# A four-layer graph network: layer 2 on stacked rows, and layer 3's attention by factors

**Profile.** One profiled execution on the slowest core, in us unless ns is written; L12 is line 12 of the kernel. 1 busy time (PEld: TensorE's weight loads), 2 busy tenths in 40 slices (PEclk: granted clock), 3 DMA queues, 4 the chain that ended last, 5 costly groups with the idle time before them and its releaser, 6 DMA issues.

```text
span 139.7 us, 1987 instructions; the slowest of 8 cores (129.9 to 139.7 us)
## 1 busy us (share of the span) xinstructions
PE 122.6 (88%) x694; PEld 105.7 (76%) x694; DVE 83.7 (60%) x247; ACT 46.8 (33%) x93; POOL 29.1 (21%) x65
## 2 busy tenths in 40 slices
PE   7789999998994499999987799999999879889672
PEld 7685688857893399986987798988887669859551
DVE  0549593798879993858689603004869933037262
ACT  0443757466576122294551000020333202000140
POOL 8474710752001720000006002000201200013000
PEclk9999999999999956999999855557999996555899
DMA  3989997000000000000000000000000010000102
GB/s 74 250 205 338 336 338 288 20 0 2 0 5 0 2 0 0 0 0 5 0 0 0 2 0 5 0 0 0 0 0 0 0 42 0 0 0 0 38 0 75
DMA packets 2933, 7.07 MB, mean 51 GB/s; under 512 B 459, under 2 KB 1483, under 8 KB 2668
## 3 DMA queue, kind: packets, MB, share of 16 engines
q1 hardware_dynamic: 2304, 6.45, 14.6%
q10 hardware_dynamic: 620, 0.51, 1.5%
HBM read 6.43 MB, written 0.52 MB: 50 GB/s over the span
## 4 chain that ended last, share of the span: by engine, by line
PE 68%; DVE 18%; ACT 6%; DMA 3%; issue 3%; POOL 1%; DVEq 0%; ACTq 0%
PE pC L582 6%; PE pC L571 4%; PE pB L306 4%; PE pB L307 3%; PE pB L308 3%; PE pD L306 3%; PE pB L327 3%; DMA x_all<-in_dram 3%; PE pA L483 2%; PE pD L307 2%; PE pD L308 2%; PE pB L375 2%; DVE st L885 2%; PE pA L306 2%; PE pB L483 2%
## 5 line engine op out<-in xcount | busy, mean ns | idle before, releaser
L327 PE MATMUL pB<-ones 128*128 128x128 f32 x84 | 16.0, 325 | 1.0 <-DVE ones L811 1.0
L327 PEld LDWEIGHTS pB<-ones 128*128 128x128 f32 x84 | 14.1, 233 | 2.0 <-DVE ones L811 1.0
L885 DVE BATCH_NORM_STATS2 st<-x_all 128x6 f32<-128x128 f32 (+1 forms) x28 | 6.7, 279 | 4.1 <-DMA x_all<-in_dram 3.9
L582 PEld LDWEIGHTS pC<-hidr,tail_s 128*128 128x128 f32 x40 | 8.8, 333 | 0.0
L582 PE MATMUL pC<-hidr,tail_s 128*128 128x12 f32 (+3 forms) x40 | 8.6, 374 | 0.0
L1639 POOL TENSOR_TENSOR ve<-mv,epsln 128x2 f32<-128x2 f32 x4 | 0.8, 193 | 36.2 <-DVE mv L890 36.2
L571 PEld LDWEIGHTS pC<-t,tail_s 128*128 128x128 f32 x40 | 6.7, 256 | 0.5 <-ACT t L1474 0.5
L571 PE MATMUL pC<-t,tail_s 128*128 128x12 f32 (+3 forms) x40 | 6.7, 310 | 0.3 <-ACT t L1474 0.3
L1648 POOL TENSOR_TENSOR ve<-mv,epsln 25x2 f32<-25x2 f32 x2 | 0.7, 362 | 28.3 <-DVE mv L890 28.3
L1005 DVE TENSOR_TENSOR nm_lo<-pA,nm_hi 128x512 fp32r<-128x512 f32 x1 | 0.7, 692 | 9.1 <-ACT nm_hi L1439 9.1
L1632 POOL TENSOR_TENSOR ve<-mv,epsln 128x2 f32<-128x2 f32 x4 | 1.7, 420 | 20.5 <-DVE mv L890 20.5
(11 more groups left out here) (418 smaller groups left out, 369.6 us busy)
## 6 DMA issues: line engine op xcount, KB each, us to landing
tail_s<-in_dram SPq DMA_DIRECT2D x1, 1749.0 KB, 17.1
raw_c<-in_dram SPq DMA_DIRECT2D x1, 1088.0 KB, 12.3
adjT_all<-in_dram SPq DMA_DIRECT2D x4, 256.0 KB, 8.3
in_s<-in_dram SPq DMA_DIRECT2D x1, 576.0 KB, 10.6
gate_s<-in_dram SPq DMA_DIRECT2D x1, 576.0 KB, 12.4
x_all<-in_dram SPq DMA_DIRECT2D x2, 256.0 KB, 6.2
out_dram<-x_all SPq DMA_DIRECT2D x4, 128.0 KB, 1.7
w_raw<-in_dram ACTq DMA_DIRECT2D x1, 256.0 KB, 5.8
```

The lines of the kernel that those rows point to most:

```text
L327: mm(o[:, 0:P], ones[:], ones[:], start=True, stop=True)
L582: i = mm(pC[:, a:a + n], v2_s[:, g, c, :], hidr[:, c, a:a + n], start=(c == 0), stop=(c == C2 - 1))
L885: i = v.bn_stats(ln_st[k][0:n, q, :], tile)
```

**Old kernel.**

| | before |
|---|---|
| time, median of 3 runs | 141.64 us (141.1 to 141.97) |
| the profiled execution's own time | 141.43 us |
| its span, slowest core (core 1) | 139.7 us, mean granted clock 0.866 |
| core 7 | 139.2 us, 0.877 |
| core 6 | 135.9 us, 0.884 |
| the other five cores | 129.9 to 130.9 us, 0.921 or 0.922 |
| busy on core 1 | PE 122.6 us, DVE 83.7, ACT 46.8, POOL 29.1 |
| chain that ended last, core 1 | PE 68%, DVE 18%, ACT 6%, DMA 3%, issue 3% |

**Reference program.**

```python
# x: (32, 256, 128), adj: (32, 256, 256); layers 0 and 1 (a GIN layer, then conv + messages + GRU) come first
GROUPS = [list(range(25)), [0..8], [0, 9..14], [6, 7, 8, 12, 13, 14], [3, 4, 5, 9, 10, 11]]
def graph_conv(x, adj, W, b):                 # symmetric normalisation of adj + I
    A = adj + eye(n); dinv = rsqrt(sum(A, -1))
    return relu((dinv[:, :, None] * A * dinv[:, None, :]) @ (x @ W) + b)
h = relu(layernorm(x))                        # layer 2: only the first 25 nodes ("joints") change
for g, idx in enumerate(GROUPS):
    hid = graph_conv(h[:, idx], adj[:, idx][:, :, idx], W1[g], b1[g])      # 128 -> 256
    out_g = graph_conv(hid, adj[:, idx][:, :, idx], W2[g], b2[g])          # 256 -> 128
    fused = fused.at[:, idx].add(softmax(fusion_w)[g] * out_g)
x = x + fused
h = relu(layernorm(x))                        # layer 3
h = h @ W_w.T + W_b
e, f = h @ a1, h @ a2
u = adj * exp(e[:, :, None] + f[:, None, :] + a_b)
x = x + (u / sum(u, 2)) @ h
```

**Modification.** Layer 2: the rows of groups 1 to 4 stand on the 128 partitions, a block of 32 for each group, and those of group 0 on 64 others. Activations are the stationary operand and weights move (256 columns). Biases enter through a matmul of five rows. The aggregation is done with the hidden rows as stationary operand, so that it comes out transposed. Both pairs' normalised adjacencies are prepared at once during pair 0. Layer 3: exp(e + f) is split into exp(e) and exp(f); the adjacency itself is the stationary operand, the values are scaled by exp(f), and exp(e) is applied at the end. The 25 joint rows of a graph get weight 0 in that sum, and their share is added by further matmuls once layer 2 is done. Two DMA loads are added (`rows_in`, `joint_in`). The order of TensorE's work changes and the `idle()` calls in it too.

The core of the diff:

```diff
-STACK = [(g, a, n) for g, nodes in enumerate(GROUPS) for a in range(2) for n in nodes]
-NS = len(STACK)
-G_START = [min(i for i, s in enumerate(STACK) if s[0] == g) for g in range(NG)]
-G_SIZE = [2 * len(nodes) for nodes in GROUPS]
+STACK = [(32 * (g - 1) + a * len(GROUPS[g]) + k, g, a, n)
+         for g in range(1, NG) for a in range(2) for k, n in enumerate(GROUPS[g])]
+JR = 64
 JP = 32 + JOINTS
+ALL_JOINTS = [(32 * a + n, 0, a, n) for a in range(2) for n in range(JOINTS)]
...
+            def hidden2_bias(p):
+                at_first(pe, p, rows_loaded, 16)
+                if p:
+                    pe.wait_ge(done["gm"], 2)
+                    pe.wait_ge(done["x4"], 1)
+                else:
+                    pe.wait_ge(done["x1"], 2 * Q)
+                    pe.wait_ge(done["x2"], 1)
+                mm(bank_stack(p)[:, 0:HID2], sel_s, b1g_r, start=True, stop=False)
+                mm(bank_joints(p)[0:JR, 0:HID2], sel_z, b1g_r, start=True, stop=False)
             def spread1(p):
+                at_first(pe, p, done["dgv"], 4)
                 pe.wait_ge(done["xj"], p + 1)
...
+                mm(pC[:, 0:P], xj[:], jm[:, p, :], start=True, stop=True)
+                mm(pC[:, P:P + JR], xj[:], nT[0:JR, 2 * p + 1, 0:JR], start=True, stop=True).then_inc(done["t1_mm"], 1)
+            def hidden2(p):
+                at_first(pe, p, loaded, 16)
+                pe.wait_ge(done["t1"], p + 1)
+                for b in range(NG - 1):
+                    r = slice(32 * b, 32 * b + 32)
+                    i = mm(bank_stack(p)[r, 0:HID2], t1[:, r], v1_s[:, b + 1, :], start=False, stop=True)
+                i.then_inc(done["hids_mm"], 1)
+                mm(bank_joints(p)[0:JR, 0:HID2], t1[:, P:P + JR], v1_s[:, 0, :], start=False, stop=True).then_inc(done["hidz_mm"], 1)
+            def spread2(p):
+                pe.wait_ge(done["hs"], p + 1)
+                mm(pC[:, 0:P], hs[:, 0:P], nT[:, 2 * p, :], start=True, stop=True).then_inc(done["us0_mm"], 1)
+                mm(bank_stack(p)[:, 0:P], hs[:, P:HID2], nT[:, 2 * p, :], start=True, stop=True).then_inc(done["us1_mm"], 1)
+                pe.wait_ge(done["hz"], p + 1)
+                for c in range(C2):
+                    i = mm(bank_joints(p)[:, c * JR:(c + 1) * JR], hz[:, c * P:(c + 1) * P], nT[0:JR, 2 * p + 1, 0:JR],
+                           start=True, stop=True)
+                i.then_inc(done["uz_mm"], 1)
+            def output2_stack(p, c):
+                if c == 0:
+                    pe.wait_ge(done["us0"], p + 1)
+                    mm(pC[:, 0:D], sel_s, b2g_r, start=True, stop=False)
+                else:
+                    pe.wait_ge(done["us1"], p + 1)
+                for b in range(NG - 1):
+                    r = slice(32 * b, 32 * b + 32)
+                    i = mm(pC[r, 0:D], us[:, c, r], v2_s[:, b + 1, c, :], start=False, stop=(c == C2 - 1))
                 if c == C2 - 1:
...
+                    i.then_inc(done["zs_mm"], 1)
+            def output2_joints(p):
+                pe.wait_ge(done["uz"], p + 1)
+                o = bank_joints(p)[0:JR, 0:D]
+                mm(o, sel_z, b2g_r, start=True, stop=False)
+                for c in range(C2):
+                    i = mm(o, uz[:, c, :], v2_s[:, 0, c, :], start=False, stop=(c == C2 - 1))
+                i.then_inc(done["zz_mm"], 1)
             def fuse(p):
...
+                pe.wait_ge(done["zrs"], p + 1)
+                mm(bank_stack(p)[0:JR, 0:D], back, zrs[:], start=True, stop=True).then_inc(done["fus_mm"], 1)
+            def joint_transpose(p):
+                pe.wait_ge(done["xc5"], p + 1)
+                nc.tensor.transpose(pC[:, 0:JR], xc5[:], ident[0:JR, 0:JR]).then_inc(done["j_tr"], 1)
+            def project_joints(p):
+                pe.wait_ge(done["jT"], p + 1)
+                mm(pC[0:JR, 0:D + 2], jT[:], w3x, start=True, stop=True).then_inc(done["jp_mm"], 1)
...
             def project3(p, g):
                 if g == 0:
                     at_first(pe, p, prep3)
                     pe.wait_ge(done["h4T"], p + 1)
...
+                for t in range(TILES):
+                    q = g * TILES + t
+                    i = mm(bankD(p)[g][:, t * (D + 2):(t + 1) * (D + 2)], h4T[:, q * P:q * P + P], w3x, start=True, stop=True)
+                i.then_inc(done["pr_mm"], 1)
+            def attend(p, g):
+                pe.wait_ge(done["hx"], 2 * p + g + 1)
+                for nt in range(TILES):
+                    for mt in range(TILES):
+                        mm(bankD(p)[g][:, nt * (D + 1):(nt + 1) * (D + 1)], adjT(p, g, mt * NODES + nt * P, P),
+                           hx[:, g * TILES + mt, :], start=(nt == 0 and mt == 0), stop=False, skip_group_check=True)
+            def attend_joints(p, g):
+                at_first(pe, p, joint_loaded, 16)
+                pe.wait_ge(done["jhx"], p + 1)
+                for nt in range(TILES):
+                    i = mm(bankD(p)[g][:, nt * (D + 1):(nt + 1) * (D + 1)], adj_j[:, p, g, nt * P:(nt + 1) * P], hxj[:],
+                           start=False, stop=True, skip_group_check=True)
+                i.then_inc(done["u3_mm"], 1)
...
             back_transposes(0)
             project_msg(1)
             conv2_even(1, 0)
-            idle()
             conv2_even(1, 1)
-            idle()
             conv2_even(1, 2)
+            hidden2_bias(0)
             distances(1, 1)
             conv2_even(1, 3)
-            idle()
+            spread1(0)
             conv2_even(1, 4)
-            idle()
-            spread1(0)
             conv2_even(1, 5)
+            hidden2(0)
             conv2_even(1, 6)
-            hidden2(0, 0)
             conv2_even(1, 7)
-            hidden2(0, 1)
+            spread2(0)
             conv2_even(1, 8)
             messages(1, 0)
+            output2_stack(0, 0)
+            output2_joints(0)
+            output2_stack(0, 1)
+            messages(1, 1)
             conv2_sum(1, 0)
-            output2(0, 0, 1, 2, 3, 4)
+            fuse(0)
             conv2_sum(1, 1)
-            messages(1, 1)
-            y_transpose(0)
             conv2_sum(1, 2)
+            h4_transposes(0)
             conv2_sum(1, 3)
-            idle()
-            spread2(0)
             conv2_sum(1, 4)
+            joint_transpose(0)
             gate_r_h2(1)
+            project3(0, 0)
+            project3(0, 1)
+            project_joints(0)
             conv2_sum(1, 5)
-            fuse(0)
             conv2_sum(1, 6)
             conv2_sum(1, 7)
             conv2_sum(1, 8)
             gate_hn(1)
-            idle()
             gate_r_nmp(1)
-            idle()
             gate_n_nmp(1)
-            h4_transposes(0)
+            attend(0, 0)
+            attend(0, 1)
+            gate_z_early(1)
             gate_r_conv(1)
             gate_n_conv(1)
-            gate_z_early(1)
             gate_z_conv(1)
-            norm_transpose(1)
-            idle()
-            project3(0, 0)
-            idle()
-            idle()
+            attend_joints(0, 0)
+            attend_joints(0, 1)
+            idle_last(4)
             back_transposes(1)
-            joint_spread(1)
-            idle()
-            idle()
-            idle()
-            idle()
-            idle()
-            attend(0, 0)
+            hidden2_bias(1)
+            idle_last(5)
             spread1(1)
-            hidden2(1, 0)
-            idle()
-            hidden2(1, 1)
-            idle()
-            project3(0, 1)
-            idle()
-            output2(1, 0, 1, 2, 3, 4)
-            y_transpose(1)
+            idle_last(1)
+            hidden2(1)
+            idle_last(1)
             spread2(1)
-            idle()
+            h4_transposes(1)
+            output2_stack(1, 0)
+            output2_joints(1)
+            output2_stack(1, 1)
+            project3(1, 0)
             fuse(1)
-            idle()
-            attend(0, 1)
-            idle()
-            idle()
-            h4_transposes(1)
-            project3(1, 0)
-            idle()
             project3(1, 1)
+            idle_last(2)
+            joint_transpose(1)
             attend(1, 0)
+            project_joints(1)
             attend(1, 1)
-            idle()
+            attend_joints(1, 0)
+            attend_joints(1, 1)
...
+            def joint_rows(p):
+                at_first(dve, p, edges_cleared)
+                dve.wait_ge(done["go_tr"], p + 1)
+                before(dve, "x3s", p)
+                for a in range(2):
+                    c = slice(a * NODES, a * NODES + P)
+                    i = v.tensor_tensor(xjs[32 * a:32 * a + JOINTS, :], bankB(p)[2][0:JOINTS, c], x_tile(p, a * TILES)[0:JOINTS, :], ALU.add)
+                i.then_inc(done["xjs"], 1)
...
             def residual2(p):
+                dve.wait_ge(done["zrz"], p + 1)
+                link(v.tensor_tensor(xz[:], xjs[:], zrz[:], ALU.add))
                 dve.wait_ge(done["fus_mm"], p + 1)
...
```

(179 more changed lines are left out.)

424 lines of the change are left out of this document (194 added, 230 removed).

**Outcome.** Change in run time: +6.0%.

The changed kernel takes 149.99 us (median of 4 runs, 149.81 to 150.16), the kernel before 141.81 us (4 runs, 141.1 to 142.19). The ratio is 1.0605, 95% interval 1.0463 to 1.0747: 6% slower. Forecast were 136 us and a range of 128 to 142. Medians here are taken over all runs of a kernel; over its fast runs alone they differ from these by at most 0.8 us.

What follows compares the result with a forecast made beforehand. TensorE was taken to bound the kernel, first as a full queue, then in a chain with VectorE, plus a clock term on the slowest core. 141.6 - 7.5 + 3 = 137, likeliest 136 us with a possible clock gain; range 128 to 142.

Steps and rivals of the forecast that it cites:

- the sum of the end and of the middle: Whole kernel at an unchanged clock: 141.6 us, less 7.5 at the end, plus 3 in the middle, giving 137.
- The end gets 7.5 us shorter: From the residual of layer 1 of pair 1 to the end, 30.5 us: layers 2 and 3 together save 7.5.
- the 2.5 forecast: Layer 2 of pair 1: 2.5 us off for a lost transpose, copy, two bias operations and some interleaved pair 0 work.
- the 5: Layer 3 of pair 1: its share of the 7.5 us saving, since all nodes' work runs beside layer 2.
- The estimate of 9 us for the joints' path: End of layer 3: of 14.2 us from x3, only joints' path, last products and store remain, an estimated 9.
- Layer 2's matmuls stay about as dear: Layer 2 of pair 1: seven 256-column matmuls at 0.77 us give 5.4; twelve output products about 4.6 against 4.09.
- The middle gets 3 us longer: Layer 1 of pair 1 with pair 0's layer 2 between: seven idle matmuls go (-2), pair 0's work adds 5.
- The gap ahead of layer 2 of pair 0 closes, and the low clock of the middle may go: Middle: the 1.65 us TensorE gap shrinks; if the low stretch vanishes, another 8 us go, chance a quarter.
- The slower case: Middle: wider matmuls cost double at 0.50, +8 there against -5 at the end, 144.5 us; slower by over 1%: 0.11.

**Why the prediction was wrong.**

The kernel was to go from 141.8 to 136 us and went to 150.0.

**The main cause** is a standstill of TensorE that the changed order puts ahead of the transposes that end layer 1 of pair 1. Four idle matmuls, which wait for the last attention output of pair 0, stand there, and VectorE does this output behind the gates. The stretch from the last gate matmul to the transposes went from 2.5 us to 7.6 to 7.8 on all cores. TensorE is idle for 4.8 us of it, and behind that the granted clock is 0.50, on four of the eight cores all through layer 2 of pair 1 (17.8 us at 0.50 for what core 7 does in 10.7). With the wait taken away and ten more idle matmuls in the gap, nothing else changed, the kernel took 138.72 us instead of 149.99: 11.3 us.

The kernel before has a standstill of its own, 1.65 us ahead of layer 2 of pair 0, and seven idle matmuls there brought it from 141.76 to 135.56 us: 6.2 us. The 8.2 us by which the change made the kernel slower divide so:

- 5.1 us are what standstills cost more in the changed kernel than in the one before (11.3 less 6.2). How they divide between the wait and the clock depends on the order in which the two are mended. With the gap filled first, the wait is worth 3.2 us (141.94 to 138.72) and the clock 1.9 (149.99 to 141.94, less the 6.2). With the wait taken away first, the wait is worth 0.8 (149.99 to 149.22, within the spread of the runs) and the clock 4.3 (149.22 to 138.72, less the 6.2).
- 3.2 us are left when both kernels have their standstills filled: 138.72 us against 135.56. On the average over the cores in the profiled executions, the start is 3.1 us longer, the middle 5.5, the stretch from the last gate matmul to the transposes 2.3, and what follows 6.7 shorter, 4.2 in all; the slowest cores are nearer to each other, 135.8 against 133.2. Single pieces of it were not run alone.

**The step that failed** is the sum of the end and of the middle. It had no term for a new standstill ahead of the transposes of pair 1, nor for a clock that falls behind it; besides, the gain at the end was put too high and the loss in the middle too low, as follows.

**Point by point.**
- *The end gets 7.5 us shorter.* Mis-sized, and then lost. From the back transposes of pair 1 to the end the kernel before needs 31.5 us (core 0) and the changed one 26.2 on core 7, where the clock comes back early: 5.3 us, at best. Of the two parts, layer 2 gave more than the 2.5 forecast (16.3 to 10.7 us), but a part of that is the clock, 0.75 before and 0.93 on core 7. Layer 3 gave nothing of the 5: 15.2 us from the fusion to the end before, 15.4 after (11.8 to the last matmul instead of 12.4, but more behind it). The estimate of 9 us for the joints' path took the products of all other nodes for done by then. They are not: TensorE's order has the joints' projection between the attention of the two graphs, and VectorE the joints' values ahead of the second graph's, so that the second graph's matmuls start 1.4 us after the projection and then still take 2.1 us (core 7, timeline of TensorE):

```profile
128.53 0.70 PE L647 MATMUL pC<-tail_s,jT 128*64 128x130 f32 x2
130.64 2.09 PE L670 MATMUL pD<-hx,adjT_all 128*128 128x129 f32 x8 [1.42 <-DVE hx L1232]
```

  On core 4, at 0.50, the end took 34.7 us, longer than before.
- *Layer 2's matmuls stay about as dear*, seven of 256 columns at 0.77 us each. The unit was read too low: 0.77 us is the piece of such a matmul that stood on the chain of waits, and at 0.50 one takes 1.1 us (L604, 1.12). But four of the seven ran side by side (L602, 1.08 us for the four), so that on core 4 all seven took 4.5 us against 5.4 forecast. Two errors of opposite sign met there, and that the sum came near is luck.
- *The middle gets 3 us longer.* Mis-sized: 5.5 us from back transposes to the last gate matmul (26.2 to 31.7). TensorE is busy for 3.8 us more (24.64 to 28.46), and idle for 1.6 more although the old gap of 1.65 us is gone. It waits three times for results of pair 0 that the queue asks for too early: 1.3 us ahead of the fusion, 1.4 ahead of the attention, 0.4 ahead of the bias. With the attention put behind the gates, so that its own 1.8 us leave the stretch too, and the reset gate in front, the stretch took 29.4 us. Core 0 of the kernel before, windows: its middle, and layer 2 of pair 1:

```profile
70.66:96.94 26.28, 24.64 (x170) 22.08 (x170) 15.94 (x46) 6.13 (x13) 4.60 (x9) 1.00 0.00 1
99.42:115.68 16.26, 13.84 (x81) 12.12 (x80) 6.63 (x24) 2.47 (x7) 1.35 (x2) 0.75 0.03 9
```

- *What stands ahead of all that was left out.* It takes 2 to 3 us more. Both pairs' degrees (L1135 to L1138, 1.8 us from first to last) are now computed ahead of the low part of the messages, for which the queue then stands idle for 1.6 us. Core 7, timeline of VectorE, and below it that of TensorE:

```profile
57.13 0.68 DVE L1135 TENSOR_TENSOR hb<-tail_s,kst 128x512 f32<-128x512 f32 x1
57.85 0.69 DVE L1136 TENSOR_REDUCE deg<-hb 128x4 f32<-128x512 f32 x1
...
59.75 0.69 DVE L1040 TENSOR_TENSOR nm_lo<-pB,nm_hi 128x512 fp32r<-128x512 f32 x1
```

```profile
60.54 0.47 PE L321 MATMUL pB<-h_hi,hh_hi 128*128 128x512 f32 x1 [1.61 <-issue]
...
88.66 0.43 PE L639 MATMUL pD<-zrs,kst 128*64 128x128 f32 x2 [1.31 <-DVE zrs L1162]
...
99.00 2.05 PE L670 MATMUL pB<-hx,adjT_all 128*128 128x129 f32 x16 [1.42 <-DVE hx L1232]
```

  That this order is the cause of the 2 to 3 us is read from the trace; it was not tried alone.
- *The gap ahead of layer 2 of pair 0 closes, and the low clock of the middle may go.* Right in the main: the gap is down from 1.65 us to 0.45 at most, and five of the eight cores (3 to 7) have 1.00 all through the middle. Core 2 has a low stretch there all the same, from 79.3 to 86.1 us, with no longer idle time just ahead of it than 0.6 and 0.45 us, so a standstill is not the only thing that this low stretch follows. What failed is that the clock was counted as a pure gain with a chance of a quarter, while a standstill three times as long was put ahead of layer 2 of pair 1.
- *The slower case* of the forecast, doubled matmuls in the middle at 0.50, came on one of the cores with 1.00 around it (core 2, 34.7 us for the middle) and did not set the time: the slower cores 3, 4 and 6 have 31.7 or 31.8 us there. The time came out slower by another way.

By the Trainium skill, TensorE: Matmul & The Clock Gate, "Part 1: The HAM clock gate", the low clock is the default and activity lifts it. The runs with filled gaps agree: the clock stayed at 1.00, and ten matmuls that compute nothing brought the kernel from 149.22 to 138.72 us. Core 4 of the changed kernel does not: its clock stayed at 0.50 through 17.8 us in which TensorE shows as busy throughout.

**What to carry to other kernels.**

Price a change of TensorE's order by its standstills as well as by its sum of work: go through the new queue, write down for each matmul what it waits for, and look where the engine that delivers it has other work in front. A spare matmul that keeps the engine awake must wait for nothing; with a wait in front it is idle just when it is needed, and holds up what stands behind it. And when some cores do the same work 9 us faster than the slowest, first fill the gap ahead of its low stretch: here seven added matmuls were worth 6.2 us, more than the 5.8 forecast for the whole change.

**What the runs showed of the hardware.**

- A standstill of TensorE of 1.65 us in the kernel before was followed by a granted clock of 0.50 on some cores and by 1.00 on others, over the same work. In the changed kernel 4.8 us, and in its variants 2.6 and 2.9 us (the last behind another one of 0.7), were followed by 0.50 on all eight cores. Idle times of 1.3 and 1.4 us in the full queue of the middle were followed by 1.00 on cores 3 to 7, and idle times of 0.4 us and less between the gates and the fusion were too, with the gap filled. But on core 2 of the changed kernel 0.50 began at 79.3 us, with idle times of no more than 0.6 and 0.45 us in the 10 us before. How soon the clock came back differed: core 7 of the changed kernel had 1.00 again from 114 us on, and core 4 had 0.50 up to the end, over the same work. What decides that was not found.
- In the profiled execution of the changed kernel two of the eight cores had 0.85 in long stretches (core 0, 60 to 106 us) in which cores 3 to 7 had 1.00.
- Four matmuls of 32 output rows, on four different groups of 32 output partitions, took as long as one: L602 (four matmuls of 256 columns) 1.08 us against 1.12 for L604 (one of 256 columns, with 64 output rows) at 0.50, and 0.64 against 0.65 at 1.00. The forecast had summed them. The Trainium skill, TensorE: Matmul & The Clock Gate, "Part 3: Packing small matmuls — row/col tiling", says of matmuls with a small output dimension that on distinct column groups they run side by side, and gives 2.38 times for three of them; here four ran in the time of one.
